# A two-layer graph network on one core: its stages in one block, the general path under one condition, first index copies ahead of the stores

## The chip, the cores and the metric

One core of a Trainium2 chip runs the whole program. The metric is the device time of one execution in microseconds (us), as a median over runs of the same kernel.

## The reference, cut to what matters

There are 100,000 nodes with 128 features and 50,000 edges, sorted by destination. Two residual layers, each on a normalised copy of x, need a sum over the incoming edges of every node, twice each:

```python
h = relu(layernorm(x))
a = relu(mlp1(h + segment_sum(h[src], dst)))        # GIN, hidden width 256
x = x + mlp2(a + segment_sum(a[src], dst))
h = relu(layernorm(x))
n = segment_sum(h[src], dst) / max(degree, 1)       # SAGE
h = relu(h @ W_self1 + n @ W_neigh1 + b1)
n = segment_sum(h[src], dst) / max(degree, 1)
x = x + h @ W_self2 + n @ W_neigh2 + b2
```

## The kernel before, in words

The nodes are cut into 200 groups of 500 (125 partitions by 4 places). The program begins with a sorting stage (lines 131 to 362): it loads weights and edges, counts where each group's edges begin, gathers them, and writes three tables into SBUF: which source row each edge slot takes (`idx_all`), where it is added (`loc_all`), and a weight. A group has 3 windows of up to 125 slots. The stage also writes a verdict, `whole`: 1 if every edge found a slot, 0 if not.

Four stages follow, `phase1` (line 485), `phase2` (693), `phase3` (924) and `phase4` (1068), one for each sum over edges with the dense layers behind it. Each goes over the 200 groups and has a program for every engine. SP loads a group's own rows and stores its results (`move`, line 472, two DMAs each); GpSimd (POOL) issues 3 indirect DMAs per group that gather the source rows (`gathers`, 453); VectorE (DVE) and ScalarE (ACT) split, normalise and evict; TensorE (PE) transposes the own rows, adds the gathered rows by one-hot matmuls, and multiplies with the weights, each product as three matmuls of split numbers. `steps` (374) runs the first five groups, an unrolled loop, and the rest; the engines keep in step by semaphores alone. The rings hold four groups, so a stage starts with loads and gathers of groups 0 to 3. In phases 3 and 4, DVE copies the indices for the gathers from the table into a ring (`index`), five groups ahead; in phases 1 and 2 POOL copies them itself (line 459).

Each stage stands in a block of its own. At the end of a block every engine drains and all meet at a barrier. SP's program ends with a wait until the stage's last stores have landed (lines 533, 749, 962, 1124), so the next stage reads finished rows. Every engine's program in a stage is the body of a condition (`when`, line 468), which first loads the verdict from SBUF into a register:

```python
return eng.If(eng.value_load(whole[0:1, 0:1], min_val=0, max_val=1) == want)
```

Before its first groups, DVE clears the unused partitions of each own-row buffer (lines 622, 847, 1022, 1193). In phases 1, 2 and 4 SP waits for this (`s_zero`) before its first load; in phases 3 and 4 the index copies stand behind it on DVE, and the gathers wait for the copies.

After phase 4 comes a general path that works for any graph: `windows_by_node`, four `sum_over_edges` (1270), `degrees_by_node`, and the four phases again with other windows. These are 14 more blocks, each with its barrier, whose bodies run only if the verdict is 0. For the given input it is 1, and every engine jumps over each body.

Of the kernel before, what the change touches and what calls it, by code (L numbers as in the profile page):

```python
# [50 lines left out]
def gnn_program(nc, x, src, dst, w1, b1, w2, b2, w3, b3, w4, b4, ws1, wn1, c1, ws2, wn2, c2, out):  # L51
# [20 lines left out]
    with ctx:  # L72
# [47 lines left out]
        rows = [sb(f"rows{q}", [128, PLACES, HID]) for q in range(RING)]  # L120
        idx_ring = [sb(f"idx_ring{q}", [128, PLACES], I32) for q in range(RING)]
        pick = [sb(f"pick{q}", [128, PICKW]) for q in range(RING)]

# [6 lines left out]

        with ExitStack() as own:
# [42 lines left out]
            tallied, summed = ss("su_tallied"), ss("su_summed")  # L174

            ps_cnt, ps_pk, ps_w = banks[0], banks[1], banks[2]
            block = own.enter_context(nc.Block())

            @block.sync
            def _(sp):  # L180
# [3 lines left out]
                for k, w in enumerate((ws2, wn2)):  # L184
                    sp.dma_start(wf["wo"][:, :, IN_F * k:IN_F * (k + 1)],
                                 w.rearrange("(k p) n -> p k n", p=128)).then_inc(wloaded, 16)

            @block.scalar
            def _(act):
# [9 lines left out]
                nc.scalar.activation(bhi["c1"][:], bstage["c1"][:], ACT.Copy).then_inc(hi_done, 1)  # L199

            @block.gpsimd
            def _(pool):
# [22 lines left out]
                for win, edges in ((dwin, dst), (swin, src)):  # L225
                    table = edges.rearrange("(r c) -> r c", c=SUB)
                    for g in range(TG):
                        for k, ind in enumerate((row_i, row2_i)):
# [3 lines left out]
                                bounds_check=ER - 1, oob_is_err=False).then_inc(win_in, 16)  # L232

            @block.tensor
            def _(pe):
# [16 lines left out]
                last.then_inc(turned, 1)  # L252

            @block.vector
            def _(dve):
# [106 lines left out]
                then(V.scalar_tensor_tensor(out=loc_all[P, 0:T], in0=bad[P], scalar=-1000.0, in1=ndf[P], op0=ALU.mult, op1=ALU.add))  # L362
# [122 lines left out]
        def phase1(win, table, width, edges):  # L485

            phase, tag = "p1_", f"p1{"ge"[edges]}_"
            with ExitStack() as own:
                st = lambda name, shape, dt=F32: sb(name, shape, dt, own)
                ss = sem  # L490
                xo = [st(f"{tag}x{q}", [128, PLACES, IN_F]) for q in range(RING)]
# [16 lines left out]
                s_dve, s_zero = ss(f"{phase}dve"), ss(f"{phase}zero")  # L508
# [3 lines left out]
                block = own.enter_context(nc.Block())  # L512

                @block.sync
                def _(sp):
                  with when(sp, edges):
# [19 lines left out]
                def _(pool):  # L536
                  with when(pool, edges):
# [13 lines left out]
                def _(dve):  # L551
                  with when(dve, edges):
# [68 lines left out]
                    for q in range(RING):  # L621
                        last = V.memset(xo[q][96:128], 0.0)
                    last.then_inc(s_zero, 1)
# [8 lines left out]
                def _(act):  # L632
                  with when(act, edges):
# [37 lines left out]
                def _(pe):  # L671
                  with when(pe, edges):
# [18 lines left out]
                    steps(pe, step)  # L691

        def phase2(win, table, width, edges):

            phase, tag = "p2_", f"p2{"ge"[edges]}_"
            with ExitStack() as own:
                st = lambda name, shape, dt=F32: sb(name, shape, dt, own)
                ss = sem
                ho = [st(f"{tag}h{q}", [128, PLACES, HID]) for q in range(RING)]
# [21 lines left out]
                s_dve, s_zero = ss(f"{phase}dve"), ss(f"{phase}zero")  # L721
# [4 lines left out]
                block = own.enter_context(nc.Block())  # L726

                @block.sync
                def _(sp):
                  with when(sp, edges):  # L730
# [11 lines left out]
                    sp.wait_ge(s_zero, 1)  # L742
                    for q in range(RING):
                        move(sp, ho[q], hg[q], h_in[q])
# [7 lines left out]
                def _(pool):  # L752
                  with when(pool, edges):
# [13 lines left out]
                def _(dve):  # L767
                  with when(dve, edges):
# [77 lines left out]
                    for q in range(RING):  # L846
                        last = V.memset(ho[q][96:128], 0.0)
                    last.then_inc(s_zero, 1)
# [7 lines left out]
                def _(act):  # L856
                  with when(act, edges):
# [32 lines left out]
                def _(pe):  # L890
                  with when(pe, edges):
# [30 lines left out]
                    steps(pe, step)  # L922

        def phase3(win, table, width, edges):
# [570 lines left out]
```

## Time and profile before

| | |
|---|---|
| median of 3 runs | 4919.53 us (4916.25 to 4921.64) |
| the profiled execution | 4919.94 us |
| its span, first to last instruction | 4918.2 us |
| PE busy | 4649.8 us (95%) |
| DVE, ACT, POOL busy | 88%, 67%, 67% |
| mean granted TensorE clock | 0.987 of full speed |

The span is what the profile shows of the execution; some 1.7 us lie around it. Busy times are sums over the span, and branches, register loads and semaphore waits don't count as busy. Times in the rows are microseconds from the span's start, "x4" counts instructions taken together, and in brackets stands the idle time of the engine before the first of them with what ended it. A queue's name ends in q: SPq is SyncE's sequencer, which issues the DMAs, and PEq is the matmul engine's; as a releaser, PEq is another engine's arrival at the same barrier.

### The profile page before, as it was taken

To read this page: it belongs to the slowest core of one execution; us is meant where nothing else is said; L and a number is where in the kernel's file an instruction comes from. 1 tells how busy PE (TensorE), PEld (TensorE's weight loads), DVE (VectorE), ACT (ScalarE), POOL (GpSimd) and SP (SyncE) were. 2 spreads that over 40 slices of the span, in tenths; PEclk is the share of its full clock that TensorE was granted. 3 is DMA by queue.
4 is the path that set the end of the run, shared out by engine and by line. 5 is a ranking of instruction groups with operands and counts; after the bars stand their busy time and mean duration, and the time that the engine had idled before them with its cause. 6 is when DMAs were issued, how large, how long until landed. Compare 5 with 4: busy or idle time off the path is not lost. (4 is left out here: it accounts for less than half of the span.)

```text
span 4918.2 us, 115950 instructions
## 1 busy us (share of the span) xinstructions
PE 4649.8 (95%) x32062; PEld 4275.6 (87%) x32062; DVE 4345.1 (88%) x14325; ACT 3271.4 (67%) x5415; POOL 3307.2 (67%) x2849
## 2 busy tenths in 40 slices
PE   0899999999989999999999799999997999999996
PEld 0799999999878888888888799999996888888885
DVE  6899999999879999999999788888886888888885
ACT  0799999999867777777777344444445666666664
POOL 3777777777566666666665688888875777677773
PEclk9999999999989999999999899999998999999998
DMA  0455555555477777777776566666667888888884
GB/s 22 124 152 150 152 150 150 153 149 153 133 182 192 191 192 192 190 192 194 192 191 178 142 191 191 191 190 192 192 184 187 224 225 224 224 224 226 225 224 129
DMA packets 561576, 880.25 MB, mean 179 GB/s; under 512 B 265432, under 2 KB 274836, under 8 KB 561494
## 3 DMA queue, kind: packets, MB, share of 16 engines
q1 hardware_dynamic: 309902, 720.94, 51.3%
q0 software_dynamic: 250752, 158.40, 15.5%
q8 instruction: 28, 0.46, 0.0%
q14 instruction: 54, 0.44, 0.0%
q10 hardware_dynamic: 840, 0.01, 0.0%
HBM read 644.92 MB, written 308.00 MB: 194 GB/s over the span
## 5 line engine op out<-in xcount | busy, mean ns | idle before, releaser
L463 POOL DMA_INDIRECT rows<-h_rows,p4e_indices x600 | 802.8, 1338 | 369.0 <-DVE p4e_indices L1145 233.3
L463 POOL DMA_INDIRECT rows<-in_x_dram,idx_ring x600 | 825.9, 1376 | 324.1 <-POOL idx_ring L459 169.1
L463 POOL DMA_INDIRECT rows<-h_rows,idx_ring x600 | 799.1, 1332 | 324.6 <-POOL idx_ring L459 168.4
L463 POOL DMA_INDIRECT rows<-x_rows,p3e_indices x600 | 766.1, 1277 | 231.6 <-issue 161.2
L411 ACT ACTIVATE act_f<-bank,b_col 128x500 f32<-128x500 f32 x800 | 537.6, 672 | 293.5 <-PE bank L395 293.4
L411 ACT ACTIVATE ahi<-bank,b_col 128x500 fp32r<-128x500 f32 x800 | 539.6, 675 | 0.0
L1042 ACT ACTIVATE p3e_h<-bank 125x1024 f32<-125x1024 f32 x200 | 204.7, 1024 | 475.9 <-PE bank L395 473.5
L393 PE MATMUL bank<-tlo,w_hi 128*128 128x500 f32 x1200 | 506.6, 422 | 1.4 <-ACT ahi L411 1.4
L394 PE MATMUL bank<-thi,w_lo 128*128 128x500 f32 x1200 | 468.2, 390 | 0.0
L395 PE MATMUL bank<-thi,w_hi 128*128 128x500 f32 x1200 | 468.1, 390 | 0.0
L393 PE MATMUL bank<-w_lo,ahi 128*125 128x256 f32 x1600 | 451.0, 282 | 0.0
L395 PE MATMUL bank<-w_hi,ahi 128*125 128x256 f32 x1600 | 449.4, 281 | 0.0
L394 PE MATMUL bank<-w_hi,alo 128*125 128x256 f32 x1600 | 449.1, 281 | 0.0
L434 PE MATMUL bank<-pick,rows 125*128 125x168 f32 x2400 | 412.5, 308 | 0.0
L1221 ACT ACTIVATE p4e_yt<-bank,c_col 128x500 f32<-128x500 f32 x200 | 135.6, 678 | 360.7 <-PE bank L395 360.7
L1170 DVE TENSOR_TENSOR tlo<-bank,thi 128x1000 fp32r<-128x1000 f32 x200 | 239.8, 1199 | 133.4 <-ACT thi L1226 132.9
L434 PEld LDWEIGHTS bank<-pick,rows 125*128 125x128 f32 x2400 | 351.7, 192 | 0.0
L643 ACT ACTIVATE p1e_x<-p1e_x,p1e_nmr,p1e_rstd 125x128 f32<-125x128 f32 x800 | 328.4, 484 | 1.1 <-DVE p1e_nmr L594 1.1
L444 PE MATMUL bank<-p2e_ones_at,p2e_rhi 125*128 125x168 f32 x1200 | 310.5, 292 | 6.9 <-DVE p2e_rlo L786 6.9
L393 PEld LDWEIGHTS bank<-w_lo,ahi 128*125 128x125 f32 x1600 | 296.7, 185 | 8.5
L444 PE MATMUL bank<-p4e_ones_at,p4e_rhi 125*128 125x168 f32 x1200 | 288.9, 282 | 15.1 <-DVE p4e_rlo L1162 10.6
L394 PEld LDWEIGHTS bank<-w_hi,alo 128*125 128x125 f32 x1600 | 297.5, 186 | 0.0
(222 smaller groups left out, 16137.8 us busy)
## 6 DMA issues: line engine op xcount, KB each, us to landing
h_rows<-p1e_h SPq DMA_DIRECT2D x200, 448.0 KB
p2e_h<-h_rows SPq DMA_DIRECT2D x200, 448.0 KB
h_rows<-p3e_h SPq DMA_DIRECT2D x200, 448.0 KB
p4e_h<-h_rows SPq DMA_DIRECT2D x200, 448.0 KB
x_rows<-p2e_x SPq DMA_DIRECT2D x200, 227.5 KB
p3e_x<-x_rows SPq DMA_DIRECT2D x200, 227.5 KB
p4e_x<-x_rows SPq DMA_DIRECT2D x200, 227.5 KB
p1e_x<-in_x_dram SPq DMA_DIRECT2D x200, 224.0 KB
```

The costliest lines, as they stand in the source:

```text
L393: nc.tensor.matmul(out_ap, lh, rl, start=(first and n == 0), stop=False)
L394: nc.tensor.matmul(out_ap, ll, rh, start=False, stop=False)
L395: done = nc.tensor.matmul(out_ap, lh, rh, start=False, stop=(last and n == len(parts) - 1))
L411: last = nc.scalar.activation(to[q][:, b, :], psA[:, 512 * b:512 * b + GROUP], ACT.Relu, bias=bias_col[bias][:, b:b + 1])
L434: done = nc.tensor.matmul(bank[:, :, win.step * w:win.step * w + win.span], rows_q[P, w, col:col + 128], window_of(win, pick_q, w).rearran ...
L444: done = nc.tensor.matmul(bank[:, :, win.step * w:win.step * w + win.span], part[P, w, col:col + 128], window_of(win, pick_q, w).rearrange ...
L463: nc.gpsimd.indirect_dma_start(out=rows[q][P, w, 0:width], out_offset=None, in_=table, in_offset=bass.IndirectOffsetOnAxis(ap=ring[q_idx][ ...
L643: last = A(xo[r][P, j, :], xo[r][P, j, :], ACT.Relu, bias=nmr[q][P, j:j + 1], scale=rstd[q][P, j:j + 1])
L1042: A(hs[q][P].rearrange("p j f -> p (j f)"), psH[q][P], ACT.Relu).then_inc(s_hs, 1)
L1170: V.tensor_tensor(by_block(tlo[q]), by_bank(psO), by_block(thi[q]).bitcast(F32), ALU.subtract).then_inc(s_tlo, 1)
L1221: A(yt[q][:].rearrange("p j c -> p (j c)"), psY[q][:, 0:GROUP], ACT.Identity, bias=bias_col["c2"][:, 0:1]).then_inc(s_yt, 1)
```

## The change

All stages share one block, so that the barriers between them, and the drains ahead of them, are gone. Instead each program of phases 2 to 4 begins, on every engine, with waits for the last stores of the phase before (`stored`). The verdict is loaded once on each engine, behind the sorting stage, and kept in a register (`read_verdict`). The clearing of unused partitions moves into the sorting stage on DVE, for buffers that all phases share (`hpad`, `xpad`). SP loads two groups at a phase's start, waits for group 0's gathers, and then issues the other loads; it no longer waits for DVE. In phases 3 and 4, DVE's first five index copies stand ahead of its waits for the stores. The general path becomes one conditional body on each engine, in which a semaphore count takes the place of the barriers between its parts.

Of the phases, the part of SP is that of phase 2 (phases 1 and 4 change alike; phase 3 had no `s_zero`), the part of DVE that of phase 4 (phase 3 alike).

```diff
+        hpad = [sb(f"hpad{q}", [128, PLACES, HID]) for q in range(RING)]
+        xpad = [sb(f"xpad{q}", [128, PLACES, IN_F]) for q in range(RING)]
+        verdict_of = {}
+        def read_verdict(eng):
+            verdict_of[eng.engine] = eng.value_load(whole[0:1, 0:1], min_val=0, max_val=1)
...
+        graph = ctx.enter_context(ExitStack())
+        block = graph.enter_context(nc.Block())
...
-            block = own.enter_context(nc.Block())
...
+                sp.wait_ge(judged, 1)
+                read_verdict(sp)
...
+                for q in range(RING):
+                    V.memset(hpad[q][96:128], 0.0)
+                    V.memset(xpad[q][96:128], 0.0)
                 dve.wait_ge(consts, 1)
...
-                then(V.scalar_tensor_tensor(out=loc_all[P, 0:T], in0=bad[P], scalar=-1000.0, in1=ndf[P], op0=ALU.mult, op1=ALU.add))
+                V.scalar_tensor_tensor(out=loc_all[P, 0:T], in0=bad[P], scalar=-1000.0, in1=ndf[P], op0=ALU.mult, op1=ALU.add).then_inc(judged, 1)
+                dve.wait_ge(judged, 1)
+                read_verdict(dve)
...
-            return eng.If(eng.value_load(whole[0:1, 0:1], min_val=0, max_val=1) == want)
+            return eng.If(verdict_of[eng.engine] == want)
...
+        class General:
...
+            def run(self, name, eng):
+                with when(eng, 0):
+                    for done_before, program in self.programs[name]:
+                        wait(eng, all_through, done_before)
+                        program(eng)
+                        eng.drain()
+                        eng.sem_inc(all_through, 1)
+        @contextmanager
+        def stage(eng, edges, stored):
+            if edges:
+                with when(eng, 1):
+                    for s, v in stored:
+                        eng.wait_ge(s, v)
+                    yield
+            else:
+                yield
...
                 @block.sync
                 def _(sp):
-                  with when(sp, edges):
+                  with stage(sp, edges, before):
...
-                    sp.wait_ge(s_zero, 1)
-                    for q in range(RING):
+                    for q in range(2):
+                        move(sp, ho[q], hg[q], h_in[q])
+                    sp.wait_ge(r_in[0], 16 * win.n)
+                    for q in range(2, RING):
                         move(sp, ho[q], hg[q], h_in[q])
                     for q in range(RING):
                         move(sp, xo[q], xg[q], x_in[q])
...
                 @block.vector
                 def _(dve):
-                  with when(dve, edges):
+                  with stage(dve, edges, []):
                     def index(k, r):
                         V.tensor_copy(indices[r][P, 0:win.n], idx_all[P, bass.ds(k * win.n, win.n)]).then_inc(copied, 1)
+                    for q in range(RING + 1):
+                        index(q, q)
+                    for s, v in before:
+                        dve.wait_ge(s, v)
...
-                    for q in range(RING):
-                        last = V.memset(ho[q][96:128], 0.0)
-                    last.then_inc(s_zero, 1)
-                    for q in range(RING + 1):
-                        index(q, q)
...
+        stored = phase1(BY_EDGE, x, IN_F, 1, block, [])
+        stored = phase2(BY_EDGE, h1_rows, HID, 1, block, stored)
+        stored = phase3(BY_EDGE, x1_rows, STATW, 1, block, stored)
+        phase4(BY_EDGE, h2_rows, HID, 1, block, stored)
+        general = General()
+        windows_by_node(general)
...
+        @block.sync
+        def _(sp):
+            general.run("sync", sp)
```

## Rows read from the trace of the kernel before

**Rows 1.** Page, part 1: busy time, share of the span, instructions.

```profile
PE 4649.8 (95%) x32062; PEld 4275.6 (87%) x32062; DVE 4345.1 (88%) x14325; ACT 3271.4 (67%) x5415; POOL 3307.2 (67%) x2849
```

**Rows 2.** Stretches around the stage borders: busy time by engine, PEclk, DMA share, GB/s.

```profile
1346.00:1390.00 44.00, 21.69 (x116) 19.39 (x117) 18.75 (x42) 15.14 (x20) 27.59 (x28) 0.69 0.65 155
2725.00:2756.00 31.00, 10.51 (x54) 10.08 (x55) 17.24 (x66) 4.02 (x5) 17.29 (x14) 0.56 0.34 91
3696.00:3741.00 45.00, 18.11 (x86) 15.93 (x85) 18.65 (x47) 13.28 (x21) 22.90 (x18) 0.58 0.64 153
4880.00:4918.00 38.00, 0.68 (x4) 0.48 (x4) 0.69 (x1) 0.00 (x0) 0.00 (x0) 0.55 0.06 16
```

**Rows 3.** Timeline, end of the span: the last DMAs issued.

```profile
4881.43 0.76 SPq L475 DMA_DIRECT2D out_dram<-p4e_o  x2
```

**Rows 4.** Waits of SP's queue from 4880: total us, times, longest us.

```profile
SPq L696 <- PEq L696: 4.2, 1, 4.2
...
SPq L927 <- PEq L927: 3.6, 1, 3.6
...
SPq L1124 <- DMA out_dram<-p4e_o: 1.5, 1, 1.5
```

**Rows 5.** Timeline of the sorting stage: DVE's cast and POOL's clearing beside it.

```profile
6.38 6.46 DVE L273 CAST edge_f<-edge_of 100x600 f32<-100x600 int32 x1 [2.51 <-POOL ident L216]
...
8.89 3.63 POOL L221 MEMSET rows<- 128x1024 f32 x4
```

**Rows 6.** Timeline, sorting into phase 1.

```profile
123.57 0.78 DVE L362 SCALAR_TENSOR_TENSOR loc_all<-bad,ndf 125x600 f32<-125x600 f32 x1
...
126.02 2.11 DVE L622 MEMSET p1e_x<- 32x512 f32 x4 [1.67 <-issue]
127.01 1.28 POOL L463 DMA_INDIRECT rows<-in_x_dram,idx_ring  x1 [0.98 <-POOL idx_ring L459]
...
135.38 0.68 DVE L566 BATCH_NORM_STATS2 p1e_stats<-rows 125x6 f32<-125x128 f32 x3 [2.94 <-DMA rows<-in_x_dram,idx_ring]
```

**Rows 7.** Phase 1 into phase 2: timelines of SP, DVE, POOL, ACT; one wait of SP.

```profile
1342.27 5.50 SPq L475 DMA_DIRECT2D h_rows<-p1e_h  x4
...
SPq L533 <- DMA h_rows<-p1e_h: 2.3, 1, 2.3
...
1351.59 0.91 DVE L847 MEMSET p2e_h<- 32x1024 f32 x1 [10.17 <-issue]
...
1352.61 1.28 POOL L463 DMA_INDIRECT rows<-h_rows,idx_ring  x1 [1.10 <-issue]
...
1363.91 0.84 ACT L863 ACTIVATE p2e_rhi<-rows 125x768 fp32r<-125x768 f32 x1 [11.39 <-DMA rows<-h_rows,idx_ring]
1371.37 0.84 ACT L863 ACTIVATE p2e_rhi<-rows 125x768 fp32r<-125x768 f32 x1 [6.62 <-DMA rows<-h_rows,idx_ring]
```

**Rows 8.** Phase 2 into phase 3: timelines of DVE and POOL.

```profile
2731.47 2.11 DVE L1022 MEMSET p3e_hn<- 32x512 f32 x4 [3.71 <-PEq L696]
...
2734.75 1.27 POOL L463 DMA_INDIRECT rows<-x_rows,p3e_indices  x1 [49.06 <-DVE p3e_indices L983]
...
2741.38 0.17 DVE L992 COPY p3e_locs<-loc_all 125x3 f32<-125x3 f32 x1 [4.63 <-DMA rows<-x_rows,p3e_indices]
```

**Rows 9.** Groups of instructions, phase 3 from 2760 to 3680: the gathers.

```profile
L463 POOL DMA_INDIRECT rows<-x_rows,p3e_indices x582 | 743.1, 1277 | 177.4 <-issue 156.3 <-PE bank L434 21.0
```

**Rows 10.** Phase 3 into phase 4: timelines of DVE, POOL and ACT.

```profile
3702.20 0.91 DVE L1193 MEMSET p4e_h<- 32x1024 f32 x1 [10.00 <-issue]
...
3707.49 1.28 POOL L463 DMA_INDIRECT rows<-h_rows,p4e_indices  x1 [24.10 <-DVE p4e_indices L1145]
...
3720.45 1.30 ACT L1213 ACTIVATE p4e_rhi<-rows,p4e_wgts 125x256 fp32r<-125x256 f32 x3 [12.14 <-DMA rows<-h_rows,p4e_indices]
...
3726.01 1.31 ACT L1213 ACTIVATE p4e_rhi<-rows,p4e_wgts 125x256 fp32r<-125x256 f32 x3 [3.38 <-DMA rows<-h_rows,p4e_indices]
```

**Rows 11.** Page, part 5: the gathers of phase 1.

```profile
L463 POOL DMA_INDIRECT rows<-in_x_dram,idx_ring x600 | 825.9, 1376 | 324.1 <-POOL idx_ring L459 169.1
```

More of the change, by code:

```diff
@@ L536, in _ @@
                 def _(pool):
-                  with when(pool, edges):
+                  with stage(pool, edges, before):
                     bound = pool.to_reg(N - 1)
@@ L551, in _ @@
                 def _(dve):
-                  with when(dve, edges):
+                  with stage(dve, edges, before):
                     CH = 4
@@ L632, in _ @@
                 def _(act):
-                  with when(act, edges):
+                  with stage(act, edges, before):
                     A = nc.scalar.activation
@@ L671, in _ @@
                 def _(pe):
-                  with when(pe, edges):
+                  with stage(pe, edges, before):
                     def step(k, n):
@@ L691, in _, with phase2 @@
                     steps(pe, step)
-        def phase2(win, table, width, edges):
+            return [(h_out[q], MOVED * (G // 2)) for q in range(2)]
+        def phase2(win, table, width, edges, block, before):
             phase, tag = "p2_", f"p2{"ge"[edges]}_"
@@ L725, in phase2 @@
                 xg, hg, x1g = grouped(x), grouped(h1_rows), grouped(x1_rows)
-                block = own.enter_context(nc.Block())
                 @block.sync
                 def _(sp):
-                  with when(sp, edges):
+                  with stage(sp, edges, before):
                     def step(k, n):
@@ L752, in _ @@
                 def _(pool):
-                  with when(pool, edges):
+                  with stage(pool, edges, before):
                     bound = pool.to_reg(N - 1)
@@ L767, in _ @@
                 def _(dve):
-                  with when(dve, edges):
+                  with stage(dve, edges, before):
                     CH = 3
@@ L856, in _ @@
                 def _(act):
-                  with when(act, edges):
+                  with stage(act, edges, before):
                     A = nc.scalar.activation
@@ L890, in _ @@
                 def _(pe):
-                  with when(pe, edges):
+                  with stage(pe, edges, before):
                     def step(k, n):
@@ L922, in _, with phase3 @@
                     steps(pe, step)
-        def phase3(win, table, width, edges):
+            return [(x_out[q], MOVED * (G // 2)) for q in range(2)]
+        def phase3(win, table, width, edges, block, before):
             phase, tag = "p3_", f"p3{"ge"[edges]}_"
@@ L965, in _ @@
                 def _(pool):
-                  with when(pool, edges):
+                  with stage(pool, edges, before):
                     bound = pool.to_reg(N - 1)
@@ L1032, in _ @@
                 def _(act):
-                  with when(act, edges):
+                  with stage(act, edges, before):
                     A = nc.scalar.activation
@@ L1051, in _ @@
                 def _(pe):
-                  with when(pe, edges):
+                  with stage(pe, edges, before):
                     def step(k, n):
@@ L1066, in _, with phase4 @@
                     steps(pe, step)
-        def phase4(win, table, width, edges):
+            return [(h_out[q], MOVED * (G // 2)) for q in range(2)]
+        def phase4(win, table, width, edges, block, before):
             phase, tag = "p4_", f"p4{"ge"[edges]}_"
@@ L1101, in phase4 @@
                 by_bank = lambda ps: ps[:].rearrange("p (j c) -> p j c", c=COLS)[:, :, 0:SUB]
-                block = own.enter_context(nc.Block())
                 @block.sync
                 def _(sp):
-                  with when(sp, edges):
+                  with stage(sp, edges, before):
                     def step(k, n):
@@ L1127, in _ @@
                 def _(pool):
-                  with when(pool, edges):
+                  with stage(pool, edges, before):
                     bound = pool.to_reg(N - 1)
@@ L1204, in _ @@
                 def _(act):
-                  with when(act, edges):
+                  with stage(act, edges, before):
                     A = nc.scalar.activation
@@ L1235, in _ @@
                 def _(pe):
-                  with when(pe, edges):
+                  with stage(pe, edges, before):
                     def step(k, n):
@@ L1268, in _, with sum_over_edges @@
                     steps(pe, step)
[L1270 removed]
+            return [(o_out[q], MOVED * (G // 2)) for q in range(2)]
+        def sum_over_edges(name, table, width, kind, block):
             with ExitStack() as own:
```

356 lines of the change are left out of this document (190 added, 166 removed).

## The prediction

> **What bounds the kernel now.** I read the page's busy shares first. PE works 4649.8 us of a span of 4918.2, 95% [rows 1]; some 268 us are left. The windows over the stage borders come next, to see where PE is not working: it is busy 21.7 of 44 us between phases 1 and 2, 10.5 of 31 between 2 and 3, 18.1 of 45 between 3 and 4, and 0.7 of 38 at the end [rows 2]. The reader should see there that the three borders and the end hold some 107 us without TensorE work, and sorting holds most of the rest. Inside a phase PE sets the pace, but for phase 3: there POOL's gathers take 743.1 us and the idle time ahead of them 177.4, together 920.5 of a stretch of 920 [rows 9]. The change leaves the loops of the phases as they are. So it is worth what it takes out of the end of sorting, the borders and the tail.
>
> The sum is made against the profiled execution (span 4918.2, 1.7 around it, 4919.9); the median of the runs is 0.4 below. About 0.2%, 9.8 us, is what a measurement of this kernel can tell from no change.
>
> **The tail** is the largest term. SP issues the last store until 4881.43 + 0.76 = 4882.2 [rows 3] and waits 1.5 for its landing [rows 4]: results are complete at 4883.7. The remaining 34.5 us to 4918.2 belong to 14 empty blocks. SP's longest waits there are for PE's arrival at barriers, 4.2 and 3.6 us [rows 4], behind jumps of PE over a phase's program. Afterwards there is one jump per engine, a drain and a final barrier. PE, DVE, POOL and ACT can jump while the stores are on their way; SP jumps behind its wait. Its jump is bounded by 0 and the longest, 4.2 [rows 4]. It is a long jump, over five parts and four phases at once, so I take 3.0, near the long ones; drain and barrier I put at 0.6 (an estimate: the 34.5 us are 2.46 per block, jump included). Gain 34.5 - 3.6 = **30.9** (29.7 to 34). What speaks against a cheap single jump is that its distance is the sum of the old ones. The Trainium skill, "Runtime: NRT & Kernel Launch", section on instruction fetch mechanics, says that a taken branch to a target outside the prefetched window forces a fetch before execution goes on; by it the long jump costs one wait like those of PE, with which rows 4 agree, and without it the gain would be at its upper end.
>
> **Sorting.** Eight memsets are added on DVE: four of 32x1024 at 0.91 [rows 7] and four of 32x512 at 2.11 / 4 = 0.53 [rows 6], 5.8 us. They stand ahead of the cast that starts at 6.38 after 2.51 idle, so from 3.9 to 9.7. The cast took 6.46, to 12.84, though an operation on as many columns takes 0.78 [rows 6]; it ends when POOL's memsets of `rows` end, 8.89 + 3.63 = 12.52 [rows 5]. The cast was held by something on POOL's side, and the memsets lie within that time: cost 0. If they are themselves held until 12.5, what did not fit into the idle 2.51 comes behind, 3.3, with the cast 0.78: up to +4.0.
>
> **Sorting into phase 1.** The table is written at 124.35 [rows 6]; then come the verdict, the barrier, the copy of indices (0.98 idle) and the first gather at 127.01. Barrier and block entry go, the register load stays: the gather comes 0.4 earlier. SP no longer stands behind memsets that run from 126.02 to 128.13, and its loads of groups 2 and 3 wait for the gathers of group 0, which landed at 135.38, 3.9 behind the last issue (127.01 plus three gathers at 1.28 and two gaps of 0.3 [rows 9], 131.45). I take **0.6** (0.4 to 2.1, if landing falls to phase 3's 2.2, below).
>
> **Phase 1 into 2.** The stores were issued by 1347.77 and landed 2.3 later, 1350.1 [rows 7]. The gather started at 1352.61; with its index copy (1.1 idle) behind the landing it can start at 1351.6 at the latest: 1.0 earlier. The loads matter more. Group 0's gathers were issued until 1352.61 + 4.45 = 1357.05 and landed when ACT started, 1363.91, 6.9 later; group 1's until 1362.7 (copy included), landed 1371.37, 8.7 later [rows 7]. In phase 3, with lighter own rows, group 0's data were there 2.2 behind the issue (2734.75 + 4.45 against 2741.38 [rows 8]). The change lets two of the four own-row loads, and none of x, ahead. So group 0 should land 2.2 to 3.9 behind, but it frees the other loads just when group 1's gathers move. What PE waits for is group 1: from there it is not stopped again. Giving group 1 the 6.9 that group 0 had with loads beside it: 1361.7 + 6.9 = 1368.6, gain **2.8**. Bounds: the shift alone, 1.0; group 1 as free as phase 1's group 0 (3.9), 5.8.
>
> **Phase 2 into 3.** Here the gathers wait for DVE's memsets and index copies: clearing starts at 2731.47, the first gather at 2734.75 [rows 8], 3.3 later. Both go ahead, and so do barrier and register load in front of the clearing, where DVE waited for PE last (3.71). POOL can start on the landing itself, at about 2731.1. As POOL paces this phase, each us here stays to its end: **3.6** (3.0 to 4.5). The index copies cost nothing ahead of DVE's waits, since DVE idles there.
>
> **Phase 3 into 4.** The same: clearing starts 3702.20, the gather 3707.49 [rows 10]; 5.3, with barrier and register load 5.7. Group 1's gathers were issued until 3707.49 + 4.45 + 0.3 + 4.45 = 3716.7 and landed 3726.01, 9.3 later [rows 10]. At 6.9 as above: 3711.0 + 6.9 = 3717.9, 8.1 earlier. I take off 0.6, since at a granted clock of 0.58 in this stretch [rows 2] some matmuls of group 0, now under the wait for group 1, come out behind it: **7.5** (5.7 for the shift alone; 12 with group 1 landing 3.0 behind).
>
> **The clock.** Granted clock means 0.69, 0.56 and 0.58 over the border stretches [rows 2] say that part of each runs at the lower level. PE's pause there shortens by 3 to 8 us of some 20 and does not vanish, so I put no gain on it.
>
> **Added waits.** The waits for stored rows on DVE, ACT and PE stand ahead of work that needs those rows anyhow. SP's new wait has the loads of groups 2 and 3 and of x behind it; group 2 is needed two steps after group 0, and a group takes PE 4649.8 / 800 = 5.8 us on average: cost 0. If that cover is gone, PE waits for group 2 once per border, 1 to 3 us, inside the bounds.
>
> **Sum:** 0.6 + 2.8 + 3.6 + 7.5 + 30.9 = 45.4, so 4919.9 - 45.4 = 4874.5. With all low ends and the 4.0 of the memsets, 36 are saved (4884); with all high ends 58 (4862).
>
> **Rivals.**
> More: the held loads free group 1 too, so that the borders give 2 + 5 + 4 + 11 = 22: 4919.9 - 53 = 4867. For it: data come 2.2 behind the issue where traffic is light [rows 8]. Against it: the loads are only moved, and meet group 1. Chance 0.14.
>
> Less: the loads held back slow group 1 by as much as they sped group 0 up, so only the shifts are left, 0.4 + 1.0 + 3.6 + 5.7 = 10.7, and the sorting memsets show (4.0): 4919.9 - 10.7 - 30.9 + 4.0 = 4882. For it: group 1 already lands later than group 0 (8.7 against 6.9 [rows 7]). The Trainium skill, "DMA: Bandwidth & Descriptors", on arbitration, has each DMA engine take turns between queue rows packet by packet; by that, loads queued beside the gathers cost them about a turn each, whichever group is moving. No row here shows the turns. Chance 0.12.
>
> Change does not do what it says: the one body of the general path is still walked in pieces, with half the 34.5 us left: 4919.9 - 17 - 14.5 = 4888. For it: the body has many parts. Against it: one condition stands around them all. Chance 0.03.
>
> Slower: phase 3 loses its pace. It is POOL's gather with 1277 ns [rows 9]; phase 1's, with the same issue, take 1376 [rows 11]. If the ring of indices that phases 3 and 4 now share, written earlier by DVE, or other addresses of the buffers bring phase 3 to that, 600 x 0.099 = 59 us come on top: 4919.9 - 45.4 + 59 = 4934. It turns the sign from 45.4 / 600 = 0.076 us per gather. Against it: copies in the loop keep their lead of five groups, and gathers are the same instruction. Chance 0.04.
>
> **How the numbers follow.** Forecast 0.67, more 0.14, less 0.12, unfinished tail 0.03, slower 0.04. The range 4860 to 4887 is the two bounds with some 2 to 3 us for the spread of runs (4916 to 4922); it holds the first three cases. The first four cases are faster by over 0.2%, 0.96. Of the slower case 0.01 is for a half-lost pace, near 0.076 us per gather, which would measure as no change; 0.03 is slower.
>
> **What would show it.** From the last store's landing to the end of the span some 3.6 us, and no wait of SP for PE at lines of the phases. The first gather of phase 2 at or before 1351.6 less the earlier shift, of phase 3 3.6 us closer to the last stores, of phase 4 5.7 closer. ACT's first `rhi` of group 0 2.2 to 3.9 behind the last gather issue, of group 1 about 6.9. The phase 3 stretch again 4.73 us per group. Sorting's table done at 124.4; 128 would show the memsets. The forecast is wrong if PE's jump shows as 10 us or more in the tail, if phase 3 steps slow, or if group 2's own rows appear as the last to end PE's waits.

## The result, and the profile after

The changed kernel takes 4874.2 us (median of 4 runs, 4873.3 to 4882.7) against 4920.0 (4916.3 to 4921.6): a ratio of 0.9912, with a 95% interval of 0.9895 to 0.9929. Two more measurements of the same kernel gave 4872.7 (ratio 0.9904, 0.9887 to 0.9920) and 4872.9 (0.9908, 0.9891 to 0.9925). The forecast was 4874.5, within 4860 to 4887.

Its first profile belongs to the run of 4882.65, which stands 8 to 9 us above the other three; that is phase 1, and comes further down. So two executions are read here: that one, named "changed", and the profile of the second measurement, named "again" (span 4872.0).

Part 1 of the page of the changed kernel answers to [rows 1]:

```profile
PE 4653.5 (95%) x32062; PEld 4272.2 (88%) x32062; DVE 4348.4 (89%) x14317; ACT 3274.4 (67%) x5415; POOL 3322.8 (68%) x2849
```

PE does the same 32062 matmuls in nearly the same busy time (4653.5 us, 4649.8 before); it is time without them that has gone.

An eviction is here the instruction that adds or copies a group's result out of PSUM, on ACT in phases 1 and 3 and on DVE in phases 2 and 4. Evictions and gathers are placed by their starts. The windows of "again" over the three borders and the tail (columns as in [rows 2], each stretch begun within 0.6 us of the last eviction of the phase before) show where:

```profile
1344.00:1388.00 44.00, 23.52 (x119) 20.85 (x120) 15.35 (x39) 15.42 (x21) 28.68 (x27) 0.65 0.65 157
2721.00:2752.00 31.00, 12.47 (x78) 12.08 (x79) 18.33 (x70) 5.62 (x6) 20.25 (x16) 0.61 0.41 105
3691.00:3736.00 45.00, 26.58 (x140) 23.36 (x140) 23.54 (x59) 18.73 (x29) 30.09 (x24) 0.70 0.80 192
4865.00:4872.00 7.00, 0.14 (x2) 0.00 (x0) 0.69 (x1) 0.00 (x0) 0.00 (x0) 0.75 0.15 46
```

In stretches of the same length PE is busy 1.8 us more at the first border, 2.0 at the second, 8.5 at the third, and the tail is 7 us long in place of 38. The granted clock still falls at each border (0.65, 0.61, 0.70 on the mean).

The tail, in SP's waits of the changed kernel from 4862 (answering to [rows 4]; columns: waiter, releaser, us in total, times, longest):

```profile
SPq L1199 <- DMA out_dram<-p4e_o: 1.6, 1, 1.6
SPq L1565 <- PEq L1565: 0.2, 1, 0.2
```

The waits for PE at the lines of phases, 4.2 and 3.6 before, are gone; one of 0.2 at the final barrier is left.

The first gathers of phases 2, 3 and 4 in POOL's timelines of "again" (the idle time before them in brackets), which answer to the gathers of [rows 7, 8, 10]:

```profile
1349.14 1.29 POOL L488 DMA_INDIRECT rows<-h_rows,idx_ring  x1 [0.95 <-POOL idx_ring L484]
...
2727.18 1.27 POOL L488 DMA_INDIRECT rows<-x_rows,indices  x1 [45.47 <-issue]
...
3696.12 1.28 POOL L488 DMA_INDIRECT rows<-h_rows,indices  x1 [18.37 <-issue]
```

In the second and third of these the releaser is no longer DVE's index copy. Counted from the last eviction of the phase before (start to start, in "again"), the first gather comes after 5.48, 6.40 and 5.22 us; before, after 6.65, 9.95 and 10.93.

With stretches that end at evictions or at a first gather, the whole difference can be laid out (us won; "again2" is the profile of the third measurement):

| term | forecast | changed | again | again2 |
|---|---|---|---|---|
| sorting, to the table written | 0 | 0.0 | 0.3 | 0.0 |
| to phase 1's first eviction | 0.6 | 1.4 | 1.1 | 0.9 |
| phase 1, first to last eviction | 0 | -10.5 | 0.9 | 1.0 |
| border and phase 2 | 2.8 | 1.8 | 1.7 | 0.9 |
| border and phase 3 | 3.6 | 3.8 | 1.7 | 4.3 |
| border and phase 4 | 7.5 | 10.0 | 9.9 | 9.8 |
| behind the last eviction | 30.9 | 30.8 | 30.6 | 30.5 |
| sum (spans 4880.9, 4872.0, 4870.8) | 45.4 | 37.3 | 46.2 | 47.4 |

Phase 3 in "again" took 963.7 us from its first gather to its last eviction, against 961.6 and 961.1 in the two others and 961.8 before. So only 1.7 of the 3.6 us by which its gathers started earlier shows there.

### The profile page after: what moved, and what is told of

Same layout as the page of the kernel before. It is cut to its first block, busy times and chain, and to the rows that moved or that the text cites. A ratio compares the mean times of both kernels' runs of the same rounds, so it can differ in the third digit from the quotient of the medians.

```text
span 4880.9 us, 115538 instructions
## 1 busy us (share of the span) xinstructions
PE 4653.5 (95%) x32062; PEld 4272.2 (88%) x32062; DVE 4348.4 (89%) x14317; ACT 3274.4 (67%) x5415; POOL 3322.8 (68%) x2849
## 4 chain that ended last, share of the span: by engine, by line
PE 65%; POOL 18%; issue 10%; DMA 3%; DVE 3%; POOLq 0%; ACT 0%; DVEq 0%; SPq 0%
POOL rows L488 16%; PE bank L418 12%; PE bank L420 12%; PE bank L419 12%; PE bank L469 11%; PE bank L450 9%; PE bank L459 3%; PE bank L1324 3%; DMA rows<-x_rows,indices 2%; PE bank L983 2%; POOL idx_ring L484 2%; PE bank L442 1%; DVE pick L1083 1%; POOL swin L245 0%; DVE rows L1079 0%
## 5 line engine op out<-in xcount | busy, mean ns | idle before, releaser
L488 POOL DMA_INDIRECT rows<-h_rows,indices x600 | 804.9, 1342 | 356.7 <-DVE indices L1220 209.4
L488 POOL DMA_INDIRECT rows<-in_x_dram,idx_ring x600 | 788.6, 1314 | 324.1 <-POOL idx_ring L484 169.1
L488 POOL DMA_INDIRECT rows<-x_rows,indices x600 | 766.1, 1277 | 228.0 <-issue 207.0
L450 PE MATMUL bank<-ident,hpad 126*128 126x126 f32 x3200 | 447.2, 273 | 17.8 <-DMA hpad<-h_rows 17.8
L450 PEld LDWEIGHTS bank<-ident,hpad 126*128 126x128 f32 x3200 | 370.1, 141 | 68.6 <-issue 18.1
L718 ACT ACTIVATE xpad<-xpad,p1e_nmr,p1e_rstd 125x128 f32<-125x128 f32 x800 | 329.0, 483 | 9.3 <-DVE p1e_nmr L672 8.5
L484 POOL COPY idx_ring<-idx_all 125x3 int32 (+1 forms) x400 | 123.5, 309 | 271.3 <-PE bank L469 171.4
```

The costliest lines, as they stand in the source:

```text
L450: done = nc.tensor.matmul(ps[:, 512 * b + COLS * j:512 * b + COLS * j + SUB + 1], at(j), ident[0:SUB + 1, 0:SUB + 1], start=(j == 0), stop ...
L484: nc.gpsimd.tensor_copy(ring[q_idx][P, 0:win.n], idx_all[P, bass.ds(k * win.n, win.n)]).then_inc(copied, 1)
L488: nc.gpsimd.indirect_dma_start(out=rows[q][P, w, 0:width], out_offset=None, in_=table, in_offset=bass.IndirectOffsetOnAxis(ap=ring[q_idx][ ...
L718: last = A(xo[r][P, j, :], xo[r][P, j, :], ACT.Relu, bias=nmr[q][P, j:j + 1], scale=rstd[q][P, j:j + 1])
```

## The experiments

Times are medians of 4 runs, measured together with 7 runs of the kernel before. Differences of 1 to 4 us are below the 0.2% that a ratio can tell, so they are read from stretches of the profile. "First gather to last eviction" of a phase is the steadiest of these: in the three executions of the unaltered changed kernel it is 1371.6, 1371.6 and 1372.5 in phase 2 and 1168.9, 1169.1 and 1169.1 in phase 4 (before: 1372.2 and 1173.2). Where a variant leaves a phase unedited, it spreads more: 1371.0 to 1373.7 in phase 2, and up to 1170.7 in phase 4.

**The changed kernel once more** (no edit).

> The changed kernel once more, unaltered. In its profiled execution phase 1 took 1195.3 us from its first to its last eviction, against 1184.8 before, and the gathers ran 30.1 us ahead of the evictions instead of 32.0, though nothing in phase 1's loop was edited. Theory: this is a matter of one execution (the time of that execution, 4882.65, stands 9 us above the other three, 4873.3 to 4874.6); then most executions here take 4872 to 4876, and a profile with phase 1 at 1185 shows a lead of 32. Rival: the changed kernel always runs phase 1 that way and the other three were faster elsewhere; then phase 1 shows some 1195 again at a time of 4874.

4872.7 us (4872.0 to 4873.8). Phase 1 took 1183.9 and its gathers ran 31.8 us ahead of the evictions (from the end of a group's third gather, on the mean): the theory holds, phase 1's 10.5 us belong to single executions. The third measurement was the same:

> The changed kernel unaltered, as the yardstick of this call: 4872 to 4876, phase 4 from first to last eviction 1139.5 to 1139.9.

4872.9 us (4871.4 to 4876.6), phase 4 from first to last eviction 1139.95.

What is different in such an execution shows in POOL's groups from 400 to 1300, first of "again", with these columns: line, engine, operation, tiles, count, busy us, mean ns, idle before with its releasers:

```profile
L488 POOL DMA_INDIRECT rows<-in_x_dram,idx_ring x454 | 625.9, 1379 | 245.5 <-POOL idx_ring L484 127.1 <-issue 113.9 <-PE bank L459 4.6
L484 POOL COPY idx_ring<-idx_all 125x3 int32 (+1 forms) x151 | 28.8, 191 | 2.1
```

The same view of the changed kernel's first profile:

```profile
L488 POOL DMA_INDIRECT rows<-in_x_dram,idx_ring x449 | 590.4, 1315 | 243.4 <-POOL idx_ring L484 126.1 <-issue 117.3
L484 POOL COPY idx_ring<-idx_all 125x3 int32 x150 | 66.1, 440 | 2.1
```

In "again" POOL waits for PE at times (bank, 4.6 us), and an index copy takes 191 ns. In the execution with the longer phase 1 it never waits for PE, the copy takes 440, the gathers stay 29.7 us ahead and not 31.8, and ten gathers took 2.1 to 2.3 us, most of them 60 apart; the step from one eviction to the next then takes 7 us or more in place of 5.96. It happened in two of the twelve profiled executions that have the change in them (this one and one below), not in the two of kernels without it; none of the other 46 runs with the change took over 4878.1 us. Why POOL does not get its lead back was not settled.

**The general path left out.**

```diff
-        general = General()
-        windows_by_node(general)
...
-            general.run("tensor", pe)
```

> The changed kernel with the general path left out altogether (the output is unaffected: the path isn't taken for this input). Theory: SP's jump over the one general body, 2.7 us between its branch and its drain, is what is left of the 14 blocks, so from the landing of the last stores to the end 0.4 us remain in place of 3.15, and the time falls by 2.7, to about 4871. Rival: the branch costs nothing and the 2.7 us belong to the drain at the end of the program; then the end stays 3.1 us behind the landing and the time is the same.

4870.7 us (4869.4 to 4872.1), 2.0 below the changed kernel; 3.46 us from the last eviction to the end in place of 6.86. The median falls by less than the tail's 3.4, and in this profile phase 4 took 1.6 us longer from its first gather to its last eviction (1170.7 in place of 1169.1). The last stores in the timeline of this kernel, whose span is 4867.9:

```profile
4865.15 0.76 SPq L552 DMA_DIRECT2D out_dram<-p4e_o  x2
```

And in that of "again", whose span is 4872.0:

```profile
4865.89 1.03 SPq L552 DMA_DIRECT2D out_dram<-p4e_o  x2
```

From the end of their issue to the end of the span 2.0 us against 5.1. In "again" SP's branch stands at 4869.05 and its drain at 4871.77, 2.7 us apart; without the body the branch is gone and the drain follows within 0.2. The other 0.4 is a later landing of the stores. So the one jump that is left costs 2.7 us at the end of the program, as the theory had it; the median alone, with 2.0, could not tell it from noise. The rule of the Trainium skill that the prediction weighed ("Runtime: NRT & Kernel Launch", section on instruction fetch mechanics), that a taken branch out of the prefetched window has to fetch first, agrees with a wait behind the branch. The trace shows that instructions are loaded there: part 3 of the page counts 57 DMA packets of the kind "instruction" in "again" (23 and 34 on two queues) and 49 without the body (21 and 28). Seven of the 57 start behind the last eviction, one of them at 4870.21, between SP's branch and its drain; without the body there is none. For the kernel before the counts are 82, with 36 behind the last eviction, and 48 without its general path. That SP waits for one of these packets during the 2.7 us is argued from their times and not shown.

**The kernel before without its general path** (its calls from `windows_by_node()` to the last `phase4` left out, and with them 14 blocks).

> The kernel before with the 14 blocks of the general path left out (it isn't taken for this input), and nothing else changed. Theory: the tail falls from 37.5 us behind the last eviction to 3.5, as in the changed kernel without its general body, and the borders stay as they were: 4920.2 - 34 = 4886, so that the tail is two thirds of what the change brings. Rival: part of the 34 us is time that the end of a program takes anyway; then the tail is 6 to 7 and the time 4889.

4887.6 us (4886.9 to 4889.7) against 4920.9: 33.2 us. The tail is 3.48 us, the borders stay (6.87, 9.98 and 10.93 to the first gather). The changed kernel wins all of this but 3.4 us (its tail is 6.86), so that 30.5 to 30.8 of the 45.8 to 47.6 us that it gains in the three medians, two thirds, are the tail.

**All own-row loads at the phase's start**, without SP's new wait.

```diff
-                    sp.wait_ge(r_in[0], 16 * win.n)
```

> The changed kernel without SP's wait for the gathers of group 0: all own-row loads are issued at a phase's start, as before. Theory: the held loads are why group 0's rows land 2.9 us (phase 2) and 3.7 us (phase 4) behind the last issue of their gathers, where it was 6.9 and 8.5; without the wait they land 6 to 8 behind it again, group 1 8 to 9 behind, and the span from the first gather to the first eviction goes back from 36.5 towards 37.2 in phase 2 and from 29.0 towards 32.8 in phase 4: 2 to 5 us in all, 4876 to 4879. Rival: holding loads only trades group 0 against group 1; landing of group 1 gets earlier by what that of group 0 loses, and both spans stay within 0.5 us.

4876.5 us (4875.8 to 4877.1), 3.8 above the changed kernel. First gather to last eviction: 1372.2 in phase 2 (within the changed kernel's 1371.6 to 1372.5) and 1172.8 in phase 4 (3.8 more). ACT's timeline at the border into phase 4, first of "again", whose first gather stands at 3696.12:

```profile
3704.37 1.28 ACT L1287 ACT_TABLE_LOAD   x1 [12.46 <-DMA rows<-h_rows,indices]
...
3711.51 1.30 ACT L1287 ACTIVATE p4e_rhi<-rows,p4e_wgts 125x256 fp32r<-125x256 f32 x3 [3.65 <-DMA rows<-h_rows,indices]
```

The same of this kernel, with its first gather at 3694.44:

```profile
3708.42 1.28 ACT L1283 ACT_TABLE_LOAD   x1 [18.18 <-DMA rows<-h_rows,indices]
...
3712.50 1.31 ACT L1283 ACTIVATE p4e_rhi<-rows,p4e_wgts 125x256 fp32r<-125x256 f32 x3 [0.59 <-DMA rows<-h_rows,indices]
```

Gathers of group 0 are issued 4.45 us after the first, of group 1 after 9.2. Group 0's rows are there (table load begins) 3.8 us behind the issue with held loads, 9.5 without; group 1's 6.2 against 8.9. Holding loads brings both groups forward at this border. Into phase 2 it moves group 0 (from 9.7 behind its issue to 3.0), but group 1 lands 6.6 to 8.4 behind the issue in the three executions with held loads and 7.5 in the one without. So group 1, for which PE waits last there, gained nothing that can be told from the spread: the rival was right in that the span did not change, but that group 1 lost what group 0 won is not shown.

**The table load early.** The rows above show something that the prediction left out: the load of ACT's tables, 1.28 us, stands behind the wait for group 0's rows. Before, it ran at 3707.03, while ACT waited for the first rows, which it took up at 3720.45 [rows 10].

```diff
-                  with stage(act, edges, before):
+                  with stage(act, edges, []):
                     A = nc.scalar.activation
+                    if edges:
+                        A(warm[:], eps_col[:], ACT.Copy)
+                    for s, v in before:
+                        act.wait_ge(s, v)
```

> The changed kernel with one small activation on ACT ahead of the waits for the stores at the start of each phase, so that ACT's table load (1.28 us) lies beside the landing. In the changed kernel the load stands behind the wait for group 0's gathers: at 1367.95 and 3713.54, with the first rhi right behind it; before, it ran at 1351.24 and 3707.03, ahead of the data. Theory: this is a cost of the change that was not foreseen, and taking it away gives 1.3 us at the border of phases 3 and 4, where the chain goes through rhi of group 0, and 0 to 1.3 between 1 and 2, where group 1's rows decide: 1.3 to 2.6 in all, 4871 to 4873. Rival: group 1's rows decide at both borders, and no span from first gather to first eviction changes by more than 0.3.

4868.1 us (4866.4 to 4869.6), 4.6 below the changed kernel, more than both theories allow. First gather to last eviction: 1369.2 in phase 2, 1166.7 in phase 4, each about 2.4 less. But of phase 4's 2.4 only 0.3 to 0.7 lie ahead of its first eviction (28.80 in place of 29.06 to 29.51); the rest came evenly over its 200 groups. A load at the border can't do that, which led to the next run.

**The tile alone**, without the activation.

```diff
+        warm = sb("warm", [128, 1])
         verdict_of = {}
```

> The changed kernel with the small tile that the early table load writes to, but without that activation: no instruction differs, only the addresses of buffers allocated behind it. The early table load came with loops that were faster per group (phase 4 from first to last eviction 1137.9 in place of 1139.5 to 1139.9, phase 2 1332.8 in place of 1333.7 and more), which a load at the border can't explain. Theory: the addresses of the buffers do it; then this kernel shows 1138 and 1332.8 as well and takes 4870 to 4871. Rival: it hangs on the order of work at the phase's start; then it shows 1139.7 and 4873, as the changed kernel does.

4866.6, 4867.8, 4871.4 and 4881.4 us (median 4869.6). Phase 4 took 1137.5 from first to last eviction, as with the early load (1137.9) and not as in the changed kernel (1139.5 to 1140.0): the theory holds there. No instruction differs; the addresses of the buffers behind the tile do. Phase 2 took 1334.5, not 1332.8, but the difference lies in its last nine groups, 59.2 us in place of 57.6, as in five more of the fourteen profiles, with the tile or without. From the 11th to the 191st eviction the loops separate clearly (us; the kernels with the tile are the early load, this one and the three variants at the end):

| phase | five profiles with the tile | nine without |
|---|---|---|
| 1, without the two long executions | 1072.7 | 1073.3 (the two without the change: 1074.2) |
| 2 | 1206.5 to 1206.9 | 1207.3 to 1208.8 |
| 4 | 1031.4 to 1031.8 | 1032.9 to 1033.7 |

Against the middle of the changed kernels these are 0.6, 2.0 and 1.9 us, about the whole of the early load's 4.6. The profile, of the run of 4881.4, is the second one with a longer phase 1 (1196.4; index copies of 432 ns). Two of the other three runs lie where the early load's four do (4866.4 to 4869.6), the third 1.8 above. What is left for the table load is, from first gather to first eviction, 0.4 us into phase 4 (28.80 against 29.17 here), which is no more than the changed kernel's executions differ among themselves, and nothing into phase 2 (36.37 against 36.29).

**Index copies behind the stores.**

```diff
-                    for q in range(RING + 1):
-                        index(q, q)
                     for s, v in before:
                         dve.wait_ge(s, v)
+                    for q in range(RING + 1):
+                        index(q, q)
```

> The changed kernel with DVE's first five index copies behind its waits for the stores in phases 3 and 4. From the last eviction of the phase before to the first gather the changed kernel takes 6.4 us (2 to 3) and 5.2 us (3 to 4), the kernel before 9.95 and 10.9. Theory: of the 3.6 and 5.7 won there, most was the clearing of partitions, the barrier and the register load; the gather waits for one copy alone, so 0.3 to 0.6 us come back at each border (6.8 and 5.7), and the time stays within 2 us, 4872 to 4875. Rival: the copies are the larger part, each with its own turn behind the wait; then 1.5 to 2 come back at each border and the time is 4876 to 4878.

4873.8 us (4872.5 to 4874.7), where the changed kernel took 4872.7 to 4874.2 in its three measurements: no difference. To the first gather 6.55 and 5.38 us in place of 6.40 and 5.22: running the copies ahead is worth 0.16 us at either border, less than either theory.

**Phase 3's clearing back in phase 3**, copies behind it (and those of phase 4 behind its waits, as in the run before).

```diff
                     for s, v in before:
                         dve.wait_ge(s, v)
+                    for q in range(RING):
+                        last = V.memset(hn[q][96:128], 0.0)
+                    last.then_inc(s_clear, 1)
+                    dve.wait_ge(s_clear, 1)
                     for q in range(RING + 1):
                         index(q, q)
```

> The changed kernel with DVE's clearing of phase 3's four buffers put back at the start of phase 3, behind its waits for the stores, and the index copies behind the clearing. Of the 3.55 us won between the last eviction of phase 2 and the first gather of phase 3 (9.95 to 6.40) the index copies alone are worth 0.15. Theory: the clearing is worth its 2.1 us of DVE time and 1.3 are left to barrier and register load; then 8.6 to 8.8 us here, and since POOL paces phase 3 the time rises by those 2.2, to about 4875. Rival: the barrier is most of it; then 7.0 to 7.5 and a time within 1 us of the changed kernel's.

4876.2 us (4873.3 to 4876.9), 3.3 above the changed kernel measured beside it (4872.9). 8.79 us to the first gather, 2.24 more than with the copies alone behind. DVE's timeline, then POOL's:

```profile
2725.74 2.11 DVE L1064 MEMSET xpad<- 32x512 f32 x4 [2.56 <-DMA x_rows<-p2e_x]
2727.88 0.45 DVE L1060 COPY indices<-idx_all 125x3 int32<-125x3 int32 x5
```

```profile
2729.00 1.32 POOL L488 DMA_INDIRECT rows<-x_rows,indices  x1 [47.86 <-DVE indices L1060]
```

The stores' landing releases the clearing, the clearing the copies, the copies the gather: the chain that the change took apart. Of 3.55 us won there, clearing is 2.24, the copies 0.16, barrier and register load 1.16.

**Held until group 1.** With the early table load:

```diff
-                    sp.wait_ge(r_in[0], 16 * win.n)
+                    sp.wait_ge(r_in[1], 16 * win.n)
```

> The kernel with the early table load, in which SP waits for the gathers of group 1 rather than group 0 ahead of its other loads. Theory: group 1's rows are what PE waits for last at the borders into phases 2 and 4 (they land 7.1 and 5.7 us behind their issue, group 0's 3.0 and 3.7), because the held loads start when group 0 has landed; held until group 1 has landed they let it land 3 to 4 behind, and the sum from first gather to last eviction falls by 1 to 4 us in phases 2 and 4 (1369.2 and 1166.7 so far): 4862 to 4866. Rival: then the own rows of group 2 or the x rows come late and PE waits for them instead; the two sums rise by 1 to 4, 4870 to 4874.

4877.8 us (4876.2 to 4878.1), 9.7 above the early table load. Group 1 does land earlier, 2.8 us behind its issue at both borders (7.1 and 5.7 before). But in phase 2 group 3 now lands 10.1 behind its issue, in place of 3.0 with the early load; group 2 stays as late as it was (7.9, 7.7 before). One wait of PE from 1345 to 1396 is new (at this place PE waits 0.4 us for `ahi` in "again"):

```profile
PE bank L419 <- ACT ahi L437: 7.7, 1, 7.7
```

And ACT's timeline shows what stands behind it:

```profile
1381.53 0.84 ACT L946 ACTIVATE p2e_rhi<-rows 125x768 fp32r<-125x768 f32 x1 [6.71 <-DMA rows<-h_rows,idx_ring]
1382.84 0.67 ACT L437 ACTIVATE ahi<-bank,b_col 128x500 fp32r<-128x500 f32 x1
```

ACT waits 6.7 us for group 3's rows with `ahi` of group 0 queued behind, and PE waits for `ahi`. First gather to last eviction of phase 2 rose by 9.2, to 1378.4, 7.3 of them ahead of the first eviction; phase 4's stayed (1166.9). The rival was right in its direction, but it is gathered rows that come late, not own rows.

**Copies ahead, last wait behind the jump.** With the early table load, POOL copies the first four groups' indices of phase 2 ahead of its waits, and SP waits for the last stores behind the general body:

```diff
+                    for q in range(RING):
+                        nc.gpsimd.tensor_copy(idx_ring[q][P, 0:win.n], idx_all[P, bass.ds(q * win.n, win.n)]).then_inc(copied, 1)
+                    for s, v in before:
+                        pool.wait_ge(s, v)
...
             general.run("sync", sp)
+            for s, v in stored:
+                sp.wait_ge(s, v)
```

> The kernel with the early table load, and in addition: POOL copies the indices of the first four groups of phase 2 ahead of its waits for the stores, and SP's last wait for the stores stands behind the jump over the general body. Theory: the first gather of phase 2 follows the last eviction of phase 1 by 4.4 us in place of 5.5, group 1's gathers come 2 us earlier, and the tail shortens by the part of SP's 2.7 us jump that lies beside the landing, 1.5 to 1.9: 4868.1 - 3 to 4 = 4864 to 4865. Rival: rows of phase 2 are limited by the transfers, not by the issue; then only the tail's 1.5 to 1.9 show, 4866 to 4866.5.

4868.2 us (4865.2 to 4869.7): the same as with the early load alone. The tail did shorten, 5.17 us in place of 6.71. The first gather came 0.4 earlier, not 1.1, and phase 2's first eviction 37.2 behind it in place of 36.4. The gathers of groups 1 to 3 were issued 1.1, 1.9 and 3.4 us earlier, counted from the first gather, but only group 1's rows were there earlier (1.2); group 2's came 0.3 earlier and group 3's 1.8 later. That agrees with the rival, by which the transfers set the pace and not the issue.

**Loads spread out**, on top of that, in phases 2 and 4:

```diff
-                    sp.wait_ge(r_in[0], 16 * win.n)
-                    for q in range(2, RING):
-                        move(sp, ho[q], hg[q], h_in[q])
-                    for q in range(RING):
+                    for q in range(2):
+                        sp.wait_ge(r_in[q], 16 * win.n)
+                        move(sp, ho[2 + q], hg[2 + q], h_in[2 + q])
+                    move(sp, xo[0], xg[0], x_in[0])
+                    sp.wait_ge(r_in[2], 16 * win.n)
+                    for q in range(1, RING):
                         move(sp, xo[q], xg[q], x_in[q])
```

> The kernel with the early table load, POOL's early copies and the last wait behind the jump, in which SP spreads the held loads of phases 2 and 4: group 2's rows when group 0 has landed, group 3's and the first x rows when group 1 has, the other x rows when group 2 has. Theory: whatever is released at one time delays the gathers on their way then (group 1's when held until group 0, group 2's when held until group 1); spread out, no group is more than 5 us behind its issue, and the sums from first gather to last eviction, 1370.0 in phase 2 and 1166.5 in phase 4, fall by 1 to 3 each: 4862 to 4866. Rival: the same bytes must pass before PE runs steadily, so that the sums stay within 1 us, 4867 to 4869, or the late x rows stop DVE at the first evictions and they rise.

4867.6 us (4865.5 to 4869.3), the same. In phase 2 groups 0 to 3 land 3.0, 4.2, 5.2 and 3.4 behind their issue, but group 4, under way with the last x rows, 10.0; first gather to last eviction rises by 5.5, of which 1.6 are the slower last nine groups that other profiles show too. In phase 4 it falls by 1.9 (1164.6). The profiles differ more than the medians; inconclusive as a gain.

None of these variants is below the changed kernel's medians (4872.7 to 4874.2) by more than 0.14%.

## Why the prediction was right

**Tail.** Forecast 30.9 us, measured 30.5 to 30.8, and shown alone by taking the empty blocks out of the kernel before (34.0 us of tail). Its one uncertain part, SP's jump, was put at 3.0 between 0 and 4.2, and is 2.7.

**Sorting.** The memsets cost nothing: the table was done at 124.1 to 124.3 (124.35 before). The cover was the one named. DVE's timeline of the changed kernel, beside POOL's clearing:

```profile
8.89 3.63 POOL L237 MEMSET rows<- 128x1024 f32 x4
...
9.93 0.48 DVE L294 MEMSET xpad<- 32x512 f32 x1
10.43 2.41 DVE L296 CAST edge_f<-edge_of 100x600 f32<-100x600 int32 x1
```

The cast begins 4 us later than in [rows 5] and ends at 12.84 as it did then. The last of the memsets beside POOL's clearing kept its length of 0.48; the cast ends 0.3 behind POOL in both kernels, which agrees with a hold from POOL's side. No run moved POOL's clearing to show it.

**Shifts of the first gather.** Forecast 1.0, 3.6 and 5.7 us into phases 2, 3 and 4; measured 1.2, 3.6 and 5.7. Into phase 3 the runs also took the sum apart. Into phase 1 the gather came 0.5 earlier and the first eviction 0.9 to 1.4, inside the bounds of 0.4 to 2.1.

**Held loads.** This is the term of which the mechanism was right and the size was off. Beyond the shift it was put at 1.8 us for phase 2 and 1.8 for phase 4. From first gather to last eviction the three executions won between -0.3 and 0.6 in phase 2, where taking out SP's wait changes nothing clear of the spread, and 4.1 to 4.3 in phase 4, where taking it out gives 3.8 back. The step that was off is "giving group 1 the 6.9 that group 0 had with loads beside it": group 1 took 6.6 to 8.4 into phase 2 and 5.6 to 6.2 into phase 4. Why the two borders differ was not tried. In the stretch of the third border the mean granted clock rose from 0.58 to 0.70, to which the forecast gave nothing; what that is worth was not separated. That the sum fits is in part luck: the errors nearly cancel, since 10.3 was forecast for the two borders together, and with their phases 10.7 to 11.8 came.

**The table load** stood in no step. Before, it ran while ACT waited; now it starts when group 0's rows have landed. At most 0.4 us into phase 4 can be put down to that and nothing into phase 2, small beside the bounds.

**Phase 3's pace.** Its gathers from 2765 to 3685 in the changed kernel:

```profile
L488 POOL DMA_INDIRECT rows<-x_rows,indices x582 | 743.2, 1277 | 177.4 <-issue 156.3 <-PE bank L459 21.0
```

That is [rows 9] again, to 0.1 us: the slower rival did not come. A loss of pace did come, but in phase 1 and in single executions, where no row of before pointed to it; its 10.5 us are why the first profile shows a gain of 37 and the two others 46 and 47. In those two phase 1 was 0.9 to 1.0 us faster than before, with nothing edited in its loop; the forecast had put that at nothing, and it may be the addresses of the buffers, which the change moved too; that was not tried.

## What to carry to other kernels

An empty conditional block is not free: 14 of them behind the last result, each with its barrier, cost 34 us here, and one jump over all of them 2.7. At a stage border, follow the first transfer back to what releases it, and move that off the chain; here clearing was worth more than barrier and register load together (2.2 against 1.2 us), and the copies next to nothing. Loads that are held back delay whatever is on its way when they are let go, so look up which group that is, and what stands behind it on an engine that works in order.

## What was not expected of the hardware

A tile of 128x1 that nothing uses, allocated ahead of other buffers, made phase 4 faster by 2 us over 200 groups (1137.5 in place of 1139.5 to 1140.0), with the same instructions, and phase 2 by up to 2 over 180 groups (1206.7 in place of 1207.3 to 1208.8). Which buffer's address matters was not tried. Such a shift can be mistaken for the effect of an edit that adds a tile, as it was at first with the early table load. POOL's copy of three indices took 191 ns in most executions and 440 and 432 in two, in which phase 1 took 10 to 12 us more.
